# Maxima subtracted with masked rows as the stationary operand, and the first group's start reordered

## The chip, the cores and the metric

The kernel runs on one core of one Trainium2 chip. The metric is the device time of one execution in microseconds (us), the median over several runs. The core has five engines that run their own queues side by side and meet in semaphores: TensorE (PE, with its weight loads listed apart as PEld), VectorE (DVE), ScalarE (ACT), GpSimd (POOL) and SyncE (SP), which here only starts transfers.

## What is computed

The input is x of 32 sequences of 128 tokens by 128 features, and a side input of the same shape. Four residual layers follow. Only layer 1 is touched in its arithmetic; layers 2 and 3 are mixtures of feed-forward experts.

```python
x = x + lora(x, language)                     # layer 0
# layer 1: 16 heads of 8; a query attends to the keys of x and to itself
query = side + b_self
key   = concatenate([x + b_prev, side + b_self]);  value = concatenate([x, side])
score_prev = einsum('bhqd,bhkd->bhqk', q, k[:, :, :l1]) * SCALE   # masked past seq_len -> -inf
score_self = (q * k[:, :, l1:]).sum(-1) * SCALE
weights = softmax(concatenate([score_prev, score_self], -1))
x = x + (weights[..., :-1] @ v[:, :, :l1] + weights[..., -1:] * v[:, :, l1:]) @ Wo + bo
x = x + sum_of(expert(type), shared0, shared1) * softmax(gate)            # layer 2
x = x + sum_of(two experts, shared0, shared1, shared2) * softmax(gate)    # layer 3
```

## The kernel before

Sequences are worked on in eight groups of four (NB = 4). A group's layers 0 and 1 are called "attention" here, its layers 2 and 3 "feed-forward". Each engine walks the same written lists of steps and carries out those steps for which it has a handler. START holds attention of group 0 and the preparation of the weights. SECOND holds feed-forward of group 0 with attention of group 1 woven in, STEADY is the same for the six pairs that follow, and LAST is feed-forward of the last group alone. In SECOND, STEADY and LAST the lists are keyed by the feed-forward unit u (32 units of a group, 12 of layer 2 and 20 of layer 3): a step at 4.5 stands between units 4 and 5 on every engine. So the order is written by hand, and an engine that waits holds everything behind it.

The attention steps, for sequence b of the group (four in a group):

- `S` (lines 648 to 658): raw scores in fp32, four matmuls, one for each group g of 32 partitions (four heads). Each contracts over 32 rows and writes 512 columns into a PSUM bank of its own. For group 0 the scores of odd b go to the other four banks.
- `M` (1107 to 1111): the maximum over keys, by VectorE out of PSUM, two halves for each sequence, eight for a group.
- `mexp`, `mt`: ScalarE spreads the maxima to 8 columns a head (897), TensorE transposes them (664), and VectorE takes the maximum with the query's score on itself (1118) into `mt`.
- `m_heads` (889 to 892): ScalarE makes four masked, negated copies of `mt`, 128 x 512 each. `q_heads` (1101) are four masked copies of q by VectorE.
- `E` (666 to 681): the scores again, transposed: four fp32 matmuls at line 675 and, into the same banks, four fp32r matmuls at line 680 with `ones` as the stationary operand and `m_heads` as the moving one, 512 columns each. This subtracts the maxima.
- `X` (882 to 887): ScalarE's exp out of PSUM, two halves for each sequence. `AV` (683 to 696): weights times values. `fin` and `rec`: VectorE's sums and reciprocals for a pair of sequences. `att` (POOL) and `wo` (TensorE, 702) end the attention.

`E` of the next sequence waits for `X` of the one before, as both use the same four banks. One group has four `E`, so there are 32 in all, 4 in START and 28 in SECOND and STEADY.

The shared experts' weights (five pairs of matrices, e = 0 to 4) are each split into a high part (`high_w`, ScalarE, 128 x 1024) and a low part (`split_w`, VectorE, line 1054 ff., listed under line 969). They are staged in the buffers `ring[0..4]`, through which the other experts' weights later stream, so the first fetch into ring n waits for `split_w` n. e = 0 and 1 belong to layer 2, e = 2 to 4 to layer 3. In START the five `high_w` stand among the maxima, `split_w` 0 and 1 in the middle of the exps, and `split_w` 2, 3 and 4 behind `wo`. `weights` is a chain of small operations on the gates (VectorE, then one exp by ScalarE, then VectorE). `lora1`/`lora2` are layer 0 of the next group, and `proj` are its q, k and v projections.

Of the kernel before, what the change touches and what calls it, by code (L numbers as in the profile page):

```python
# [23 lines left out]
ALU = mybir.AluOpType  # L24
# [7 lines left out]
P = 128  # L32
NB = 4
# [78 lines left out]
def heads(step, name):  # L112

    return [step(name, jj) for jj in range(J)]
# [3 lines left out]
         a("lora2"), a("split_x"), a("biases"), a("proj"), a("self"), p("load"),  # L118
         a("S", 0), a("S", 1), a("M", 0), a("M", 1), a("S", 2), a("M", 2), a("M", 3), a("S", 3), a("M", 4), a("M", 5),
         *[a("high_w", e) for e in range(5)], a("M", 6), a("M", 7), a("mexp"), *heads(a, "q_heads"), a("mt"), *heads(a, "m_heads"), a("self_sub"), a("self_w"),  # L120
         a("E", 0), a("X", 0), a("X", 1), a("E", 1), a("AV", 0), a("weights"), a("X", 2), a("X", 3), a("split_w", 0), a("split_w", 1),
         a("E", 2), a("AV", 1), a("fin", 0), a("rec", 0), a("rec", 1), a("X", 4), a("X", 5),
         a("E", 3), a("AV", 2), a("X", 6), a("X", 7), a("att", 0), a("AV", 3), a("fin", 1),
         a("rec", 2), a("rec", 3), a("att", 1), p("load_s"), a("wo"), a("split_w", 2), a("split_w", 3), a("split_w", 4), p("lora1")]
# [3 lines left out]
     4: [a("self")], 5: [a("S", 0), a("M", 0)], 5.5: [a("M", 1)], 6.5: [a("q_heads", 0), a("q_heads", 1)],  # L128
     8: [a("S", 1), a("M", 2)], 8.5: [a("M", 3)], 9.5: [a("q_heads", 2), a("q_heads", 3)],
     10.75: [a("S", 2)], 11: [f("hid", 0), f("logit", 0), a("M", 4), f("soft", 0), a("M", 5), f("mix2"), a("S", 3)],  # L130
     12: [a("M", 6)], 12.5: [a("M", 7)], 13.5: [a("mexp")], 14: [f("split3")], 14.5: [a("mt")], 15: heads(a, "m_heads"),
# [12 lines left out]
     6.5: [a("mt"), l("mix3", 3)], 7: [a("q_heads", 2), a("q_heads", 3), a("m_heads", 0), a("m_heads", 1)],  # L144
     7.5: [a("m_heads", 2), a("m_heads", 3), a("self_sub")],
# [19 lines left out]
def cond_resid_kernel(nc, xT, sT, lens, labels, langs, loraA, loraBe, wqkvo, vecs, shared, experts2,  # L165
# [8 lines left out]
    with ExitStack() as ctx:  # L174
# [38 lines left out]
        ones = sb("ones", [P, P], F32R)  # L213
# [43 lines left out]
        m_heads = sb("m_heads", [P, J, NB, P], F32R)  # L257
# [47 lines left out]
        pe_s = sem("pe_s")  # L305
        pe_mt = sem("pe_mt")
# [12 lines left out]
        act_m_heads = sem("act_m_heads")  # L319
# [46 lines left out]
        LATE_CONSTS = [(gv[:], gate_vecs), (g1_sb[:], g1), (g2_sb[:], g2r), (gw1_sb[:], gw1), (gw2_sb[:], gw2r)]  # L366

# [75 lines left out]
        def _(sp):  # L443
# [5 lines left out]
            def stage(i, _):  # L449

                for dst, src in LATE_CONSTS:
                    sp.dma_start(dst, src).then_inc(late_in, 16)
                for e in range(NS):
                    sp.dma_start(ring[:, e], shared[:, e]).then_inc(stage_in, 16)

            def split_w(i, e):
                sp.wait_ge(tables_in, 16 * len(TABLES))
                sp.wait_ge(setup_dve, 2 + e)
                for n in range(e, RING if e == NS - 1 else e + 1):
                    fetch(0, n)  # L460
# [136 lines left out]
        def _(pe):  # L597
# [48 lines left out]
            def S(i, b):  # L646
                if b == 0:
                    wait(pe, dve_k_heads, i + 1)
                    wait(pe, act_self, i + 1)
                    wait(pe, act_proj, 5 * i + 5)  # L650
                elif isinstance(i, int) and i == 0:
                    wait(pe, dve_max, 2 * (b - 1))
# [5 lines left out]
                last.then_inc(pe_s, 1)  # L658

# [6 lines left out]

            def E(i, b):
                if b == 0:
                    wait(pe, dve_q_heads, J * (i + 1))
                    wait(pe, dve_max, 8 * (i + 1))  # L670
                else:
                    wait(pe, act_exp, 8 * i + 2 * b)
                for g in range(G):
                    rows = slice(J * DH * g, J * DH * (g + 1))
                    nc.tensor.matmul(bank_a[g], keys[rows, b], q_heads[rows, :, b, :], start=True, stop=False)  # L675
                if b == 0:
                    wait(pe, act_m_heads, J * (i + 1))
                for g in range(G):
                    rows = slice(J * DH * g, J * DH * (g + 1))
                    last = nc.tensor.matmul(bank_a[g], ones[rows], m_heads[rows, :, b, :], start=False, stop=True)  # L680
                last.then_inc(pe_st, 1)

            def AV(i, b):
                wait(pe, act_exp, 8 * i + 2 * b + 2)
                wait(pe, pool_vpad, NB * i + b + 1)
                if b == 0:
                    wait(pe, dve_mt, i + 1)
# [16 lines left out]
            def f1(j, u):  # L704
# [4 lines left out]
                if isinstance(j, int) and j == 0 and u == SHARED2_FIRST:  # L709
                    pe.wait_ge(setup_act, 2 + NS)  # L710
                    pe.wait_ge(setup_dve, 1 + NS)
# [108 lines left out]
            run({"biases": biases, "lora1": lora1, "lora2": lora2, "proj": proj, "self": self_, "S": S, "mt": mt_, "E": E,  # L820
# [5 lines left out]
        def _(act):  # L826
# [7 lines left out]
            def natural_(i, _):  # L834
                act.wait_ge(setup_nat, 2)
                nc.scalar.activation(w_hi[:, 0], wn[:, 0], ACT.Copy, scale=SCALE)
                high(w_hi[:, 1], wn[:, 1]).then_inc(setup_act, 1)
                high(w_hi[:, 2], wraw[:, 2])
                high(ones[:], all_sum).then_inc(setup_act, 1)
# [49 lines left out]
            def m_heads_(i, jj):  # L889
                wait(act, dve_mt, i + 1)  # L890
                nc.scalar.activation(flat(m_heads[:, jj]), flat(mt).bitcast(F32), ACT.Copy,
                                     scale=max_mask[:, jj:jj + 1]).then_inc(act_m_heads, 1)
# [35 lines left out]
            def f2(j, u):  # L928
# [4 lines left out]
                wait(act, pe_f2, UNITS * j + u + 1)  # L933

# [19 lines left out]
            def split3(j, _):  # L954
# [5 lines left out]
                 "self": self_, "m_heads": m_heads_, "mexp": mexp, "self_w": self_w, "X": X, "split2": split2,  # L960
# [5 lines left out]
        def _(dve):  # L966
# [148 lines left out]
            def mt_(i, _):  # L1115
                wait(dve, pe_mt, i + 1)
                wait(dve, act_self, i + 1)
                nc.vector.tensor_tensor(flat(mt), bank_v, flat(s_self), ALU.max).then_inc(dve_mt, 1)

# [128 lines left out]
            run({"natural": natural_, "biases": biases, "lora1": lora1, "split_s": split_s, "lora2": lora2, "split_x": split_x, "proj": proj, "q_heads": q_heads_, "M": M, "mt": mt_,  # L1248
# [78 lines left out]
```

## Time and profile before

| | us |
|---|---|
| median of 3 runs | 695.27 (694.37 to 695.59) |
| the profiled execution | 694.41 |
| its span in the trace | 692.6 |
| TensorE busy | 640.0 (92%) |
| VectorE busy | 413.1 (60%) |
| ScalarE busy | 334.3 (48%) |
| GpSimd busy | 134.4 (19%) |

The time of the profiled execution is 1.8 us above its span, which is what lies around it. A matmul's duration in the trace runs from its issue to the modelled end of its drain, and neighbours overlap. What a matmul costs the stream is therefore the distance from its start to the start of the next. An fp32 matmul shows as two records, an fp32r one as one.

### The profile page before, as it was taken

The numbers are of one execution on the slowest core, as the hardware profiler recorded it, in microseconds if no ns is written. First come the engines' busy times: TensorE is split into PE (matmuls) and PEld (weight loads), VectorE is DVE, ScalarE is ACT, GpSimd is POOL, SyncE is SP. The second block draws the span as 40 slices with busy tenths as digits, with TensorE's granted clock in tenths as the row PEclk, the third lists the DMA queues.
The fourth block names the chain that finished last, engine by engine and source line by source line (L and its number), as shares of the span: only waits on it lengthen the run. The fifth ranks groups of instructions, "written<-read, shape, count | busy, mean of one in ns | idle before, by whom it ended". The sixth has DMA issues, their size and how long they took to land.

```text
span 692.6 us, 12359 instructions
## 1 busy us (share of the span) xinstructions
PE 640.0 (92%) x4618; PEld 471.4 (68%) x4618; DVE 413.1 (60%) x835; ACT 334.3 (48%) x533; POOL 134.4 (19%) x197
## 2 busy tenths in 40 slices
PE   5564979999999999999999999999999999999996
PEld 3232848756687676876687675877677675979794
DVE  4766473586576575666666675665756575642425
ACT  2461426542744447363744537363654537444342
POOL 1111101013400260011500151010600142005000
PEclk9867989999999999999999999999999999999999
DMA  7013504202135030611225030620316030423200
GB/s 261 0 62 97 178 0 154 91 16 86 68 98 163 0 135 18 218 43 59 93 90 171 1 122 32 194 65 32 123 62 198 1 122 17 163 82 123 70 9 16
DMA packets 20003, 61.16 MB, mean 88 GB/s; under 512 B 3236, under 2 KB 3688, under 8 KB 19944
## 3 DMA queue, kind: packets, MB, share of 16 engines
q1 hardware_dynamic: 19224, 60.05, 26.5%
q8 instruction: 38, 0.62, 0.4%
q10 hardware_dynamic: 720, 0.32, 0.2%
q14 instruction: 21, 0.17, 0.1%
HBM read 58.26 MB, written 2.10 MB: 87 GB/s over the span
## 4 chain that ended last, share of the span: by engine, by line
PE 83%; DVE 12%; ACT 2%; issue 2%; DMA 1%; POOL 0%; ACTq 0%; DVEq 0%
PE banks L589 13%; PE banks L737 12%; PE banks L594 11%; PE banks L761 11%; PE banks L590 11%; PE banks L675 5%; PE banks L657 5%; PE banks L695 4%; DVE m_nat L1111 4%; PE banks L783 2%; DVE q_heads L1104 2%; PE banks L702 1%; PE banks L680 1%; PE banks L638 1%; PE banks L619 1%
## 5 line engine op out<-in xcount | busy, mean ns | idle before, releaser
L1157 DVE SCALAR_TENSOR_TENSOR h_lo<-banks,h_hi 128x512 fp32r<-128x512 f32 x160 | 110.4, 690 | 140.0 <-ACT h_hi L925 139.1
L925 ACT ACTIVATE h_hi<-banks 128x512 fp32r<-128x512 f32 x160 | 95.5, 597 | 116.6 <-PE banks L594 112.6
L737 PEld LDWEIGHTS banks<-x,ring 128*128 128x128 f32 x768 | 95.0, 195 | 16.9 <-issue 9.2
L737 PE MATMUL banks<-x,ring 128*128 128x128 f32 x768 | 105.1, 283 | 0.8 <-DVE x L1245 0.8
L761 PE MATMUL banks<-h_ex,ring 128*128 128x128 f32 x768 | 104.3, 279 | 0.0
L761 PEld LDWEIGHTS banks<-h_ex,ring 128*128 128x128 f32 x768 | 95.4, 193 | 4.9 <-ACT h_ex L922 1.4
L1111 DVE TENSOR_REDUCE m_nat<-banks 128x8 f32<-128x1024 f32 x64 | 76.5, 1216 | 12.3 <-PE banks L657 12.1
L922 ACT ACTIVATE h_ex<-banks,wab_g 128x512 f32<-128x512 f32 x64 | 44.1, 688 | 80.1 <-PE banks L737 80.0
L886 ACT ACTIVATE probs<-banks 128x1024 f32<-128x1024 f32 x64 | 63.8, 1024 | 29.3 <-PE banks L680 29.3
L589 PE MATMUL banks<-x_hi,sh_hi 128*128 128x512 f32 (+1 forms) x168 | 74.1, 441 | 0.0
L589 PE MATMUL banks<-h_hi,sh_hi 128*128 128x512 f32 x160 | 71.5, 447 | 0.1
L594 PE MATMUL banks<-h_lo,sh_hi 128*128 128x512 f32 x160 | 65.1, 407 | 1.8 <-DVE h_lo L1157 1.8
L594 PE MATMUL banks<-x_lo,sh_hi 128*128 128x512 f32 (+1 forms) x168 | 64.9, 387 | 0.0
L590 PE MATMUL banks<-x_hi,sh_lo 128*128 128x512 f32 (+1 forms) x168 | 64.8, 386 | 0.0
L590 PE MATMUL banks<-h_hi,sh_lo 128*128 128x512 f32 x160 | 62.8, 392 | 0.0
L589 PEld LDWEIGHTS banks<-h_hi,sh_hi 128*128 128x128 f32 x160 | 30.0, 187 | 32.1 <-ACT outs L937 12.3
L657 PE MATMUL banks<-k_heads,q 32*128 32x512 f32 x256 | 38.1, 669 | 11.1 <-DVE m_nat L1111 10.3
L675 PE MATMUL banks<-q_heads,keys 32*128 32x512 f32 x256 | 38.4, 670 | 6.8 <-DVE q_heads L1104 3.6
L925 ACT ACTIVATE h_ex<-banks 128x512 f32<-128x512 f32 x32 | 19.1, 597 | 52.3 <-PE banks L737 52.3
L564 POOL TENSOR_TENSOR kf<-s,k_self 128x256 f32<-128x256 f32 x16 | 11.7, 730 | 168.2 <-DVE k_self L1144 168.2
L937 ACT ACTIVATE outs<-banks 128x512 f32<-128x512 f32 x54 | 32.2, 597 | 23.3 <-PE banks L594 17.7
L589 PEld LDWEIGHTS banks<-x_hi,sh_hi 128*128 128x128 f32 x168 | 31.7, 189 | 16.4 <-issue 9.0
(160 smaller groups left out, 896.3 us busy)
## 6 DMA issues: line engine op xcount, KB each, us to landing
ring<-experts SPq DMA_DIRECT2D x96, 512.0 KB, 4.0
ring<-shared SPq DMA_DIRECT2D x5, 512.0 KB, 5.9
x<-xT SPq DMA_DIRECT2D x8, 256.0 KB, 3.0
s<-sT SPq DMA_DIRECT2D x8, 256.0 KB, 3.6
out<-x SPq DMA_DIRECT2D x7, 256.0 KB, 2.1
const<-consts ACTq DMA_DIRECT2D x1, 257.5 KB, 3.4
wraw<-wqkvo SPq DMA_DIRECT2D x1, 256.0 KB
gw_sb<-gw SPq DMA_DIRECT2D x1, 256.0 KB, 3.7
```

The source lines that it names most:

```text
L589: nc.tensor.matmul(out_ap, a_hi, b_hi, start=start, stop=False)
L590: nc.tensor.matmul(out_ap, a_lo, b_hi, start=False, stop=False)
L594: return nc.tensor.matmul(out_ap, a_hi, b_lo, start=False, stop=stop)
L657: last = nc.tensor.matmul(scores(i, b)[:, g], q[rows, b], k_heads[rows, :, b, :], start=True, stop=True)
L675: nc.tensor.matmul(bank_a[g], keys[rows, b], q_heads[rows, :, b, :], start=True, stop=False)
L737: last = nc.tensor.matmul(bank[:, cc * P:cc * P + P], ring[:, n % RING, cc * P:cc * P + P], src, start=True, stop=True)
L761: last = nc.tensor.matmul(bank[:, c * P:c * P + P], ring[:, n % RING, F + cc * P:F + cc * P + P], h_ex[:, u % 2, cc], start=(cc == 0 and o ...
L886: nc.scalar.activation(probs[:, b % 3, two].rearrange("p g j t -> p g (j t)"), bank_s[:, two], ACT.Exp).then_inc(act_exp, 1)
L922: nc.scalar.activation(dst, bank_h[u % 2], ACT.Relu, scale=wab_g[:, o - SUMMED, c:c + 1]).then_inc(act_unit, 1)
L925: nc.scalar.activation(dst, bank_h[u % 2], ACT.Relu).then_inc(act_unit, 1)
L1111: nc.vector.tensor_reduce(m_nat[:, b, heads], scores(i, b)[:, 2 * half:2 * half + 2].rearrange("p g (j t) -> p (g j) t", j=J), AXX, ALU.ma ...
L1157: nc.vector.scalar_tensor_tensor(h_lo[:, u % 2], bank_h[u % 2], 0.0, h_hi[:, u % 2].bitcast(F32), ALU.max, ALU.subtract).then_inc(dve_lo, 1)
```

## The change

Four things are changed.

1. `m_heads`, its ScalarE step and `ones` are gone. A constant `max_rows` (128 x 4 x 128, one value of the mask along each row) is made once by ScalarE. In `E` the fp32r part now has `max_rows[rows, jj]` as the stationary operand and `mt[rows, b]` as the moving one: sixteen matmuls of 128 columns each instead of four of 512. It waits for `mt` instead of for `m_heads`.
2. For group 0 `S` is replaced by `half`, of two matmuls each, and the chain from maxima to `mt` is done for sequences 0 and 1 apart from 2 and 3 (`pair_exp`, `pair_t`, `pair_max`). `E` 0 waits for the first pair, `E` 2 for the second. The first group's `q_heads` are made by ScalarE (`first_q`), behind the projections, instead of by VectorE, behind the maxima.
3. `high_w` and `split_w` of e = 2, 3 and 4 move from START to units 2.5 to 14 of SECOND. e = 3 and 4 are staged in `outs`, e = 2 in ring 5, so rings 2 to 4 are free at once and are fetched behind `split_w` 1.
4. Waits follow: the first shared unit of each matrix waits for its own split, and ScalarE's copies into `outs` tiles wait until what is staged there is read.

```diff
-         a("S", 0), a("S", 1), a("M", 0), a("M", 1), a("S", 2), a("M", 2), a("M", 3), a("S", 3), a("M", 4), a("M", 5),
-         *[a("high_w", e) for e in range(5)], a("M", 6), a("M", 7), a("mexp"), *heads(a, "q_heads"), a("mt"), *heads(a, "m_heads"), a("self_sub"), a("self_w"),
+         a("lora2"), a("split_x"), a("biases"), a("proj"), a("self"), p("load"), *heads(a, "first_q"),
+         *[a("half", k) for k in range(4)], a("M", 0), a("half", 4), a("M", 1), a("half", 5), a("high_w", 0), a("high_w", 1),
+         a("M", 2), a("M", 3), a("pair_exp", 0), a("pair_t", 0), a("half", 7), a("M", 4), a("pair_max", 0), a("half", 6),
+         a("M", 5), a("E", 0), a("X", 0), a("M", 7), a("X", 1), a("M", 6),
+         a("pair_exp", 1), a("E", 1), a("pair_t", 1), a("pair_max", 1), a("self_sub"), a("X", 2), a("X", 3),
+         a("AV", 0), a("E", 2), a("self_w"), a("X", 4), a("weights"),
+         a("split_w", 0), a("split_w", 1), a("AV", 1), a("fin", 0), a("rec", 0), a("rec", 1), a("X", 5),
...
-         a("rec", 2), a("rec", 3), a("att", 1), p("load_s"), a("wo"), a("split_w", 2), a("split_w", 3), a("split_w", 4), p("lora1")]
+         a("rec", 2), a("rec", 3), a("att", 1), p("load_s"), a("wo"), p("lora1")]
...
+     2.5: [f("high_w", 2)], 4: [a("self")], 4.5: [f("split_w", 2)], 5: [a("S", 0), a("M", 0)], 5.5: [a("M", 1)], 6.5: [a("q_heads", 0), a("q_heads", 1)],
+     7: [f("high_w", 3)], 7.5: [f("split_w", 3)], 8: [a("S", 1), a("M", 2)], 8.5: [a("M", 3)], 9.5: [a("q_heads", 2), a("q_heads", 3)],
...
             def E(i, b):
...
-                if b == 0:
-                    wait(pe, act_m_heads, J * (i + 1))
-                for g in range(G):
-                    rows = slice(J * DH * g, J * DH * (g + 1))
-                    last = nc.tensor.matmul(bank_a[g], ones[rows], m_heads[rows, :, b, :], start=False, stop=True)
+                if b == 0 and i == 0:
+                    pe.wait_ge(dve_pair, 1)
+                elif b == 0 or (b == 2 and i == 0):
+                    wait(pe, dve_mt, i + 1)
+                for jj in range(J):
+                    for g in range(G):
+                        rows = slice(J * DH * g, J * DH * (g + 1))
+                        last = nc.tensor.matmul(bank_a[g][:, jj * P:jj * P + P], max_rows[rows, jj], mt[rows, b],
+                                                start=False, stop=(jj == J - 1), skip_group_check=True)
```

On TensorE in START, from the first group's scores to its third `E` (L657/L679 scores, L664/L698 transposes of the maxima, L675/L713 and L680/L722 the two parts of `E`), before:

```order
L657 MATMUL banks<-k_heads,q 128x512 x16
L664 MATMUL banks<-const,m_exp 128x128 x4
L675 MATMUL banks<-q_heads,keys 128x512 x4
L680 MATMUL banks<-m_heads,ones 128x512 x4
L675 MATMUL banks<-q_heads,keys 128x512 x4
L680 MATMUL banks<-m_heads,ones 128x512 x4
L695 MATMUL banks<-probs,vpad 32x128 x16
L675 MATMUL banks<-q_heads,keys 128x512 x4
```

and in the changed kernel:

```order
L679 MATMUL banks<-k_heads,q 128x512 x12
L698 MATMUL banks<-const,m_exp 128x128 x2
L679 MATMUL banks<-k_heads,q 128x512 x4
L713 MATMUL banks<-q_heads,keys 128x512 x4
L722 MATMUL banks<-mt,max_rows 128x128 x16
L713 MATMUL banks<-q_heads,keys 128x512 x4
L722 MATMUL banks<-mt,max_rows 128x128 x16
L698 MATMUL banks<-const,m_exp 128x128 x2
L740 MATMUL banks<-probs,vpad 32x128 x16
L713 MATMUL banks<-q_heads,keys 128x512 x4
```

Each `E` goes from 8 to 20 matmuls, and the first two `E` stand ahead of the second pair's transposes.

On VectorE behind the first group's attention (`rec`, then `x<-banks,bias,x` which is x2, then the splits and layer 0 of group 1), before:

```order
L1144 RECIPROCAL k_self<-k_self 128x128 x2
L1151 SCALAR_TENSOR_TENSOR x<-banks,bias,x 128x512
L969 TENSOR_TENSOR sh_lo<-ring,sh_hi 128x1024 x3
L1057 COPY hot_g<-lang_hot 128x4
L1058 COPY len_g<-lens_f 128x4
L1060 COPY adapt<-hot_g 4x512
L1063 TENSOR_TENSOR adapt<-banks,hot_g 64x512
```

and in the changed kernel:

```order
L1207 RECIPROCAL k_self<-k_self 128x128 x2
L1214 SCALAR_TENSOR_TENSOR x<-banks,bias,x 128x512
L1111 COPY hot_g<-lang_hot 128x4
L1112 COPY len_g<-lens_f 128x4
L1114 COPY adapt<-hot_g 4x512
L1117 TENSOR_TENSOR adapt<-banks,hot_g 64x512
```

The three splits are gone from between x2 and `adapt`, which TensorE's `lora2` waits for. Two of them now stand among the maxima of group 1 in SECOND (VectorE of the changed kernel; `h_lo` is the low part of the shared hidden units):

```order
L1220 SCALAR_TENSOR_TENSOR h_lo<-banks,h_hi 128x512
L1023 TENSOR_TENSOR sh_lo<-ring,sh_hi 128x1024
L1220 SCALAR_TENSOR_TENSOR h_lo<-banks,h_hi 128x512
L1167 TENSOR_REDUCE m_nat<-banks 128x8 x2
L1220 SCALAR_TENSOR_TENSOR h_lo<-banks,h_hi 128x512
L1158 TENSOR_SCALAR q_heads<-q,head_mask 128x512 x2
L1220 SCALAR_TENSOR_TENSOR h_lo<-banks,h_hi 128x512
L1023 TENSOR_TENSOR sh_lo<-outs,sh_hi 128x1024
L1220 SCALAR_TENSOR_TENSOR h_lo<-banks,h_hi 128x512
L1167 TENSOR_REDUCE m_nat<-banks 128x8 x2
```

They are at units 4.5 and 7.5; the third stands at 14, ahead of `mt`.

## Rows read from the trace of the kernel before

**Rows 1.** The page's part 1: engine, busy us, share, instructions.

```profile
PE 640.0 (92%) x4618; PEld 471.4 (68%) x4618; DVE 413.1 (60%) x835; ACT 334.3 (48%) x533; POOL 134.4 (19%) x197
```

**Rows 2.** Windows: stretch, length, busy us of each engine, granted clock, DMA.

```profile
60.00:75.00 15.00, 11.45 (x44) 7.79 (x44) 8.94 (x12) 3.93 (x7) 1.27 (x1) 0.69 0.52 172
...
240.00:320.00 80.00, 78.51 (x581) 57.52 (x579) 50.11 (x97) 41.78 (x67) 17.77 (x25) 1.00 0.28 90
```

**Rows 3.** Timeline of PE in STEADY: start, us, engine, line, operation [idle before].

```profile
166.14 1.14 PE L657 MATMUL banks<-k_heads,q 32*128 32x512 f32 x8
167.21 0.40 PE L816 MATMUL banks<-weighed,const 128*128 128x16 f32 x2
...
185.01 1.14 PE L675 MATMUL banks<-q_heads,keys 32*128 32x512 f32 x8
185.57 0.81 PE L680 MATMUL banks<-m_heads,ones 32*128 32x512 f32 x4
186.31 0.50 PE L589 MATMUL banks<-x_hi,sh_hi 128*128 128x512 f32 x1
```

**Rows 4.** Timeline of PEld, the weight loads of that same `E`.

```profile
185.00 0.31 PEld L675 LDWEIGHTS banks<-q_heads,keys 32*128 32x128 f32 x8 [0.36 <-ACT probs L886]
185.54 0.20 PEld L680 LDWEIGHTS banks<-m_heads,ones 32*128 32x128 f32 x4 [0.22 <-issue]
```

**Rows 5.** Timeline of PE in LAST: short fp32 matmuls, and fp32r matmuls of four columns.

```profile
602.71 1.06 PE L761 MATMUL banks<-h_ex,ring 128*128 128x128 f32 x8
603.61 1.06 PE L737 MATMUL banks<-x,ring 128*128 128x128 f32 x8
...
635.06 0.25 PE L589 MATMUL banks<-x_hi,sh_hi 128*128 128x4 f32 x1
635.17 0.25 PE L590 MATMUL banks<-x_hi,sh_lo 128*128 128x4 f32 x1
```

**Rows 6.** Timeline of all engines in START, from the maxima to `wo`.

```profile
23.59 9.18 DVE L1111 TENSOR_REDUCE m_nat<-banks 128x8 f32<-128x1024 f32 x8 [3.11 <-PE banks L657]
34.64 0.69 DVE L1118 TENSOR_TENSOR mt<-banks,s 128x512 fp32r<-128x512 f32 x1 [0.29 <-PE banks L664]
35.37 2.56 ACT L891 ACTIVATE m_heads<-mt,max_mask 128x512 fp32r<-128x512 f32 x4 [1.93 <-DVE mt L1118]
38.83 1.94 ACT L886 ACTIVATE probs<-banks 128x1024 f32<-128x1024 f32 x2 [0.38 <-PE banks L680]
40.65 0.21 ACT L843 ACTIVATE gv<-gv 128x12 f32<-128x12 f32 x1
43.82 2.36 DVE L969 TENSOR_TENSOR sh_lo<-ring,sh_hi 128x1024 fp32r<-128x1024 f32 x2
47.81 0.48 DVE L1127 TENSOR_SCALAR k_self<-banks,half_mask 128x256 f32<-128x256 f32 x1 [1.64 <-PE banks L695]
53.33 0.48 DVE L1127 TENSOR_SCALAR k_self<-banks,half_mask 128x256 f32<-128x256 f32 x1 [1.10 <-PE banks L695]
58.59 2.08 PE L702 MATMUL banks<-kf,wraw 128*128 128x512 f32 x2 [5.33 <-POOL kf L564]
```

**Rows 7.** Timeline of all engines from `wo` to group 1's projections.

```profile
61.37 3.48 DVE L969 TENSOR_TENSOR sh_lo<-ring,sh_hi 128x1024 fp32r<-128x1024 f32 x3
66.44 0.68 DVE L1063 TENSOR_TENSOR adapt<-banks,hot_g 64x512 f32<-64x512 f32 x1
67.18 2.07 PE L619 MATMUL banks<-adapt,lora_be 68*128 68x512 f32 x2 [3.55 <-DVE adapt L1063]
69.04 1.91 PE L737 MATMUL banks<-x,ring 128*128 128x128 f32 x8
70.75 1.92 PE L761 MATMUL banks<-h_ex,ring 128*128 128x128 f32 x8
73.35 0.48 PE L589 MATMUL banks<-x_hi,w_hi 128*128 128x512 f32 x1
```

**Rows 8.** Waits of PE between 150 and 640 us: total us, times, longest.

```profile
PE banks L675 <- DVE q_heads L1104: 3.6, 6, 0.6
```

**Rows 9.** Timeline of DVE in SECOND, around units 7 to 9.

```profile
88.29 0.68 DVE L1157 SCALAR_TENSOR_TENSOR h_lo<-banks,h_hi 128x512 fp32r<-128x512 f32 x1
89.50 0.69 DVE L1157 SCALAR_TENSOR_TENSOR h_lo<-banks,h_hi 128x512 fp32r<-128x512 f32 x1 [0.53 <-ACT h_hi L925]
```

More of the change, by code:

```diff
@@ L130 @@
      10.75: [a("S", 2)], 11: [f("hid", 0), f("logit", 0), a("M", 4), f("soft", 0), a("M", 5), f("mix2"), a("S", 3)],
-     12: [a("M", 6)], 12.5: [a("M", 7)], 13.5: [a("mexp")], 14: [f("split3")], 14.5: [a("mt")], 15: heads(a, "m_heads"),
+     12: [a("M", 6)], 12.5: [a("M", 7)], 13.5: [a("mexp")], 12.75: [f("high_w", 4)], 14: [f("split3"), f("split_w", 4)], 14.5: [a("mt")],
      15.5: [a("self_sub")], 16.5: [a("self_w")], 17: [a("E", 0), a("X", 0)], 17.5: [a("X", 1)],
@@ L256, in cond_resid_kernel @@
         q_heads = sb("q_heads", [P, J, NB, P])
[L257 removed]
+        max_rows = sb("max_rows", [P, J, P], F32R)
         vpad = sb("vpad", [P, NB, G, J, J * DH])
@@ L458, in split_w @@
                 sp.wait_ge(setup_dve, 2 + e)
-                for n in range(e, RING if e == NS - 1 else e + 1):
+                for n in ((0,), (1, 2, 3, 4), (RING - 1,), (), ())[e]:
                     fetch(0, n)
@@ L658, in S, with half @@
                 last.then_inc(pe_s, 1)
+            def half(i, k):
+                b, upper = divmod(k, 2)
+                if k == 0:
+                    pe.wait_ge(dve_k_heads, 1)
+                    pe.wait_ge(act_self, 1)
+                    pe.wait_ge(act_proj, 5)
+                wait(pe, dve_max, (0, 0, 0, 0, 1, 2, 3, 4)[k])
+                if k == 6:
+                    pe.wait_ge(dve_pair, 1)
+                for g in (2 * upper, 2 * upper + 1):
+                    rows = slice(J * DH * g, J * DH * (g + 1))
+                    last = nc.tensor.matmul(scores(i, b)[:, g], q[rows, b], k_heads[rows, :, b, :], start=True, stop=True)
+                last.then_inc(pe_half, 1)
             def mt_(i, _):
@@ L818, in logit @@
                                  start=True, stop=True).then_inc(pe_logit, 1)
-            run({"biases": biases, "lora1": lora1, "lora2": lora2, "proj": proj, "self": self_, "S": S, "mt": mt_, "E": E,
+            run({"biases": biases, "lora1": lora1, "lora2": lora2, "proj": proj, "self": self_, "S": S, "half": half, "mt": mt_, "pair_t": pair_t, "E": E,
                  "AV": AV, "wo": wo, "f1": f1, "f2": f2, "hid": hid_, "tok_h": tok_h, "tok_o": tok_o,
@@ L887, in X, with first_q, pair_exp @@
                                      ACT.Exp).then_inc(act_exp, 1)
[L889 to L892, printed above, removed]
+            def first_q(i, jj):
+                nc.scalar.activation(flat(q_heads[:, jj]), flat(q), ACT.Copy,
+                                     scale=head_mask[:, jj:jj + 1]).then_inc(act_first_q, 1)
+            def pair_exp(i, c):
+                wait(act, dve_max, 4 * (c + 1))
+                two = slice(2 * c, 2 * c + 2)
+                nc.scalar.activation(m_exp[:, two].rearrange("p b h d -> p (b h) d"),
+                                     m_nat[:, two].rearrange("p b h -> p (b h)").unsqueeze(2).broadcast_to([P, 2 * H, DH]),
+                                     ACT.Copy).then_inc(act_mexp if c else act_pair, 1)
             def mexp(i, _):
@@ L1246, in mix_bank @@
                                                    ALU.mult, ALU.add).then_inc(done, 1)
-            run({"natural": natural_, "biases": biases, "lora1": lora1, "split_s": split_s, "lora2": lora2, "split_x": split_x, "proj": proj, "q_heads": q_heads_, "M": M, "mt": mt_,
+            run({"natural": natural_, "biases": biases, "lora1": lora1, "split_s": split_s, "lora2": lora2, "split_x": split_x, "proj": proj, "q_heads": q_heads_, "M": M, "mt": mt_, "pair_max": pair_max,
                  "fin": fin, "rec": rec, "wo": wo,
```

77 lines of the change are left out of this document (52 added, 25 removed).

## The prediction

> **What bounds the kernel now.** I read the page's busy shares first, then the windows, then the timeline of single stretches. TensorE is busy 640.0 of 692.6 us [rows 1]. The windows say where the rest lies: in the middle of the run TensorE is busy 78.5 of 80 us at the full clock of 2.4 GHz, while around 60 to 75 us it is busy 11.5 of 15 at a mean clock of 0.69 of it [rows 2]. So there are two regimes. In SECOND and STEADY each microsecond added to TensorE's stream is a microsecond of the run, and time taken off another engine is worth only what TensorE waits for it. In START the end is set by chains across engines, and there a shorter chain is a gain one for one. The change puts work on TensorE in the first regime and shortens chains in the second, so the forecast is a difference of two terms.
>
> **Term 1: the sixteen narrow matmuls in the 28 `E` outside START.** First what is there now. `S`, which is the fp32 part alone, takes 1.07 us from its start to the next operation's (166.14 to 167.21), and a whole `E` takes 1.30 (185.01 to 186.31) [rows 3]. The four fp32r matmuls of 512 columns therefore cost 0.23 us together. They run side by side, one on each group of 32 rows, and a 128-column piece of them streams in 0.06. The same number of columns is streamed afterwards, in four rounds of four, so if only streaming counted the cost would be nothing. But each round now needs its own four weight loads of 128 columns. A load costs 0.11 us of spacing: two fp32r matmuls of only four columns follow each other at 635.06 and 635.17, where nothing but the load can set the pace [rows 5]. Are the loads of four row groups side by side? In the `E` shown, four are done in 0.20 us, and eight, two rounds, in 0.31 [rows 4]: a round adds 0.11, and four loads within a round cost about the same as one. The second round's loads also end inside the first round's matmuls of the same row groups (all eight are done 0.31 us after the start, the matmuls run for over 1 us), so loading goes on beneath the stream. With that, the first round's loads stay hidden behind the fp32 part as they are now, and the other three set the pace: 3 x 0.11 + 0.06 = 0.39 instead of 0.23, so 0.16 more for each `E`, and 28 x 0.16 = 4.5 us. The ends are 0 (streaming alone) and the rivals below.
>
> The Trainium skill ("TensorE: Matmul & The Clock Gate", Part 3, The mechanism) says that a weight load overlaps matmuls in flight only when its row group is another one. By that rule each round is load plus stream; the row with eight loads speaks against it, and what it would cost is worked out as the first rival.
>
> **What the lost `m_heads` gives back in the 28.** Nothing, I think. The four copies take some 2.5 us of ScalarE a group, 2.56 in START [rows 6], but TensorE's wait at `E` in the steady part is for VectorE's `q_heads`, 0.6 us six times [rows 8], and that work does not change. ScalarE has about half of its time free [rows 2]. The upper bound of this gain is 3.6 us, if all of that wait were due to ScalarE's queue; no row says so, and I take 0.
>
> **Term 2a: START up to `wo`.** VectorE's eight maxima run without a gap, 9.18 us or 1.15 each, from 23.59. They stay the pace, as half the matmuls on half the row groups finish no sooner than all. Then come, one after the other, spreading, transposes, `mt` (34.64), four `m_heads` (35.37 to 37.9) and the end of `E` 0, and the first exp starts at 38.83 [rows 6]. In the changed order four maxima end at 28.2; the pair's spreading and transposes hide behind the fifth (29.3); `mt` of a pair takes under 0.5 (29.8), the sixth maximum ends at 30.9, and `E` 0 then takes 1.30 + 0.16. The first exp starts at 32.5, 6.3 earlier. `first_q` and two `high_w` on ScalarE (2.6 us by the `m_heads` row and some 3) hide behind the maxima, from 22.3 to 28.2; if they did not, the pair would be late by the excess.
>
> Most of these 6.3 us are lost again on VectorE. Its chain `weights` waits for one small exp on ScalarE, which ran at 40.65. In the new order it stands behind the fifth exp half. That is ready at: exps 32.5 to 34.4, `E` 1 to 35.9, exps to 37.9, `E` 2 to 39.4, fifth half to 40.4. So the small exp runs at about 40.5, just as now, and the two splits behind it again run from 43.8 to 46.2 [rows 6]. What is gained is that the values are then already there. `fin` of the first pair waited until 47.81 for `AV`, and would start at 46.2, 1.6 earlier. `fin` of the second pair waited another 1.10 [rows 6] and will not wait. So `wo` starts 2.7 us earlier, at 55.9 instead of 58.59. Ends: 1.2 less if one `E` falls into the half clock, as the first did, and 6.3 if the small exp is early.
>
> **Term 2b: from `wo` to group 1's projections.** Now 73.35 - 58.59 = 14.8 us [rows 6, 7]. VectorE puts three splits, 3.48 us, between x2 and `adapt`, and TensorE stands 3.55 us waiting for `adapt` [rows 7]. The splits go. `adapt` then waits for `lora1`'s matmul, which ends before layer 2's first unit does, so the wait is about 0.2 and 3.3 are gained. The rest is clock. `lora2`, one unit and one second matmul at 67.18, 69.04 and 70.75 took 2.07, 1.91 and 1.92 us, behind the long wait, where the same shapes take 1.06 at 2.4 GHz [rows 5, 7]. They ran at 1.2 GHz. With no idle stretch ahead of them the clock stays up, and about 0.9 each is gained, 2.6 together. Term 2b is 5.9 us, with 3.3 as the lower end. The transfers into rings 1 to 4 start behind `split_w` 1, at 46, instead of 2 to 5 at 63, so they are no limit. Term 2 is 2.7 + 5.9 = 8.6 us; its ends are 4.8 and 12.
>
> **Term 3: the moved splits in SECOND.** Three `high_w` of 1.0 and three `split_w` of 1.16 us (3.48 / 3). The first and third fall into idle time of VectorE of over 1.5 us. The second, at 7.5, meets 0.53 us of idle time ahead of the next `h_lo` [rows 9] and waits for its `high_w` as well, so `h_lo` and the two maxima behind it come 0.6 later. TensorE's second matmul of that unit has about half of that as slack. I take 0.3; ends 0 and 2.
>
> **The sum.** On the profiled execution: 694.41 - 8.6 + 4.5 + 0.3 = 690.6. That execution lies 0.9 below the median 695.27; the same difference of 3.8 from the median gives 691.5, which I forecast.
>
> **The rivals.**
>
> *Loads that wait for the matmuls of their own rows.* Each round is then 0.11 + 0.06, four are 0.68 instead of 0.23, so 0.45 for each `E` and 12.6 us. Time: 695.27 - 8.6 + 12.6 + 0.3 = 699.6, slower. For it: weight loads and matmuls of 32 rows change hands every 0.06 us here, which the trace shows nowhere. Against it: eight loads in 0.31 us [rows 4]. The point from which the change loses is (8.6 - 0.3) / 28 = 0.30 us for each `E`.
>
> *Narrow fp32r runs at the pace of fp32.* All fp32r rows in the trace have 512 columns or four, none 128. Four fp32 matmuls of 128 columns take 0.90 us (602.71 to 603.61) [rows 5], 0.22 each. Four rounds at that pace are 0.90 instead of 0.23: 0.67 for each `E`, 18.8 us, time 705.8. For it: nothing but the missing row. Against it: the type sets the pace at 512 columns.
>
> *START's gain does not come.* The clock falls again, or another operand (the exp halves, a split) becomes late on VectorE: the lower ends 1.5 and 3.3. Time 695.27 - 4.8 + 4.5 + 0.3 = 695.3, no change.
>
> *Loads wholly hidden.* Cost 0, time 687.0.
>
> **How the numbers follow.** The forecast, with a cost of 0.1 to 0.25 us for each `E`, has a chance of 0.50 and its own range 689 to 694. Loads hidden 0.07, serial loads 0.14, pace of fp32 0.15, START's gain missing 0.14. Leaving out the fp32 case and a little on either side, the range that should hold the time 8 times in 10 is 687 to 700. A measurement of this kernel can tell about 0.2%, 1.4 us, from no change. Faster by more than that: nearly all of 0.50, the 0.07 and a little of the missing gain, 0.57. Within it: most of the missing gain, 0.13. Slower: serial loads and fp32 pace, 0.30.
>
> **What would show it.** In the changed kernel's timeline: the distance from the start of an `E` to the next operation's, 1.46 (forecast), 1.30 (hidden), 1.75 (serial) or 1.97 (fp32 pace); the first exp at 32.5, the small exp at 40.5, `wo` at 55.9; TensorE's first projection of group 1 at 64.7, `lora2` of 1.1 and not 2.07 us; the wait for `q_heads` unchanged at 0.6. Wrong would be an `E` above 1.60, or a projection start later than 69.

## The result, and the profile of the changed kernel

Over 20 runs of each, the changed kernel takes 693.20 us and the kernel before 694.64. The ratio is 0.9984, with a 95% interval of 0.9976 to 0.9991, so it is 1.1 us faster (0.6 to 1.7). That is inside the 0.2% that I called no change. The forecast was 3.8 us faster. The profiled execution of the changed kernel has a span of 691.0 us, against 692.6. A trace shows one execution: the spans of the twenty lie between 690.7 and 693.1. Of the runs below, one execution of e10 took 794.77 us at a mean granted clock of 0.751, where every other one lies at 0.967 or above; it counts in the median of the table and not in the ratio.

The page's part 1 of the changed kernel, which answers to [rows 1]:

```profile
PE 643.6 (93%) x5002; PEld 485.7 (70%) x5002; DVE 409.8 (59%) x832; ACT 319.5 (46%) x506; POOL 134.1 (19%) x197
```

TensorE has 384 more matmuls and 3.6 us more work, and ScalarE has 14.8 us less. The timeline of PE in STEADY shows an `E` at 2.4 GHz (start, us, engine, line, operation):

```profile
185.00 1.14 PE L713 MATMUL banks<-q_heads,keys 32*128 32x512 f32 x8
185.56 0.97 PE L722 MATMUL banks<-mt,max_rows 32*128 32x128 f32 x16
186.46 0.83 PE L828 MATMUL banks<-outs,g_sb 128*128 128x4 f32 x6
```

From 185.00 to 186.46 are 1.46 us, against 1.30 in [rows 3]. This is the forecast to the hundredth. The waits of PE in the steady part keep their value for `q_heads`, as in [rows 8]:

```profile
PE banks L713 <- DVE q_heads L1158: 3.5, 6, 0.6
```

START is where the forecast and the trace part. Timeline of all engines, which answers to [rows 6] and [rows 7]:

```profile
23.50 2.00 PE L679 MATMUL banks<-k_heads,q 32*128 32x512 f32 x16 [0.73 <-issue]
...
31.99 0.55 PEld L713 LDWEIGHTS banks<-q_heads,keys 32*128 32x128 f32 x6 [0.60 <-issue]
32.04 1.87 PE L713 MATMUL banks<-q_heads,keys 32*128 32x512 f32 x6
...
34.64 1.94 ACT L931 ACTIVATE probs<-banks 128x1024 f32<-128x1024 f32 x2 [4.91 <-PE banks L722]
...
36.63 1.79 PE L713 MATMUL banks<-q_heads,keys 32*128 32x512 f32 x8 [2.04 <-ACT probs L931]
...
39.20 1.94 ACT L931 ACTIVATE probs<-banks 128x1024 f32<-128x1024 f32 x2 [2.32 <-PE banks L722]
...
43.69 0.20 ACT L887 ACTIVATE gv<-gv 128x12 f32<-128x12 f32 x1
...
46.85 2.36 DVE L1023 TENSOR_TENSOR sh_lo<-ring,sh_hi 128x1024 fp32r<-128x1024 f32 x2
...
49.13 0.48 DVE L1190 TENSOR_SCALAR k_self<-banks,half_mask 128x256 f32<-128x256 f32 x1
...
53.44 0.38 DVE L1190 TENSOR_SCALAR k_self<-banks,half_mask 128x256 f32<-128x256 f32 x1
...
58.60 2.08 PE L747 MATMUL banks<-kf,wraw 128*128 128x512 f32 x2 [9.09 <-POOL kf L573]
...
64.34 1.02 PE L628 MATMUL banks<-adapt,lora_be 68*128 68x512 f32 x2
...
67.80 0.48 PE L598 MATMUL banks<-x_hi,w_hi 128*128 128x512 f32 x1
```

Absolute times in START need care. The first scores started at 23.50 here and at 22.39 before:

```profile
22.39 2.00 PE L657 MATMUL banks<-k_heads,q 32*128 32x512 f32 x16 [0.73 <-issue]
```

Little that the change moves is on the path to this point: the targets of three transfers, and ScalarE's small copy into `ones`, which is gone. In twelve profiled executions it lay at 22.39 and 23.02 with the old START (before, e1) and at 22.38 to 23.88 with the new one, so the same edit gives both ends, and most of the difference is chance. That a few tenths belong to the edit can't be ruled out. I therefore measure from the first scores. The first exp is 11.1 us behind them instead of 16.4, which is 5.3 gained. The small exp is 20.2 behind instead of 18.3, so it is later. `wo` is 35.1 behind instead of 36.2, 1.1 gained. From `wo` to group 1's projections it takes 9.2 us instead of 14.8, 5.6 gained.

The windows of the changed kernel show the clock (stretch, length, busy us of PE, PEld, DVE, ACT, POOL, granted clock, DMA share, GB/s):

```profile
20.00:30.00 10.00, 6.62 (x37) 2.74 (x35) 6.18 (x7) 7.15 (x11) 2.87 (x12) 1.00 0.00 0
30.20:33.50 3.30, 3.30 (x17) 2.19 (x18) 2.90 (x5) 0.00 (x0) 0.00 (x0) 0.50 0.03 5
33.70:36.90 3.20, 1.16 (x26) 1.01 (x22) 0.94 (x1) 2.24 (x3) 0.00 (x0) 1.00 0.01 3
37.10:40.30 3.20, 3.20 (x38) 2.01 (x34) 0.48 (x2) 1.10 (x2) 0.00 (x0) 0.50 0.00 0
```

Both of the first two `E` fell for the most part into stretches at 1.2 GHz. From the start of an `E` to its exp it took 34.64 - 31.99 = 2.65 us (its first weight load stands at 31.99) and 39.20 - 36.63 = 2.57, instead of the 1.5 that I counted. This is how this execution fell out. In that of e8 (below), whose START is the same, the stretch from 33.70 to 36.50 is at the half clock too, and `wo` is 36.8 us behind the first scores. The projections are then 44.8 us behind them, against 44.3 here, as `wo` to the projections takes 8.0 us instead of 9.2.

In SECOND the second moved split stands where it was expected. Timeline of DVE, answering to [rows 9]:

```profile
82.76 0.68 DVE L1220 SCALAR_TENSOR_TENSOR h_lo<-banks,h_hi 128x512 fp32r<-128x512 f32 x1
83.48 1.23 DVE L1023 TENSOR_TENSOR sh_lo<-outs,sh_hi 128x1024 fp32r<-128x1024 f32 x1
84.62 0.69 DVE L1220 SCALAR_TENSOR_TENSOR h_lo<-banks,h_hi 128x512 fp32r<-128x512 f32 x1
```

From group 1's projections to its last scores it takes 97.66 - 67.80 = 29.9 us, against 102.78 - 73.35 = 29.4 before. The moved splits cost 0.4 us. These are the rows of PE, of the kernel before and of the changed one:

```profile
102.78 2.09 PE L657 MATMUL banks<-k_heads,q 32*128 32x512 f32 x8 [3.35 <-DVE m_nat L1111]
```

```profile
97.66 2.09 PE L664 MATMUL banks<-k_heads,q 32*128 32x512 f32 x8 [3.35 <-DVE m_nat L1167]
```

### The profile page after: what moved, and what is told of

Read it like the earlier page. It is cut to its first block, busy times and chain, and to the rows that moved or that the text cites. A ratio compares the mean times of both kernels' runs of the same rounds, so it can differ in the third digit from the quotient of the medians.

```text
span 691.0 us, 13110 instructions
## 1 busy us (share of the span) xinstructions
PE 643.6 (93%) x5002; PEld 485.7 (70%) x5002; DVE 409.8 (59%) x832; ACT 319.5 (46%) x506; POOL 134.1 (19%) x197
## 4 chain that ended last, share of the span: by engine, by line
PE 83%; DVE 12%; issue 2%; ACT 2%; DMA 1%; POOL 0%; ACTq 0%; DVEq 0%
PE banks L598 13%; PE banks L782 13%; PE banks L603 11%; PE banks L806 11%; PE banks L599 11%; PE banks L713 5%; PE banks L664 4%; PE banks L740 4%; DVE m_nat L1167 3%; PE banks L828 2%; PE banks L722 2%; DVE q_heads L1158 2%; PE banks L747 1%; PE banks L647 1%; PE banks L653 1%
## 5 line engine op out<-in xcount | busy, mean ns | idle before, releaser
L931 ACT ACTIVATE probs<-banks 128x1024 f32<-128x1024 f32 x64 | 63.8, 1024 | 44.8 <-PE banks L722 44.8
L713 PE MATMUL banks<-q_heads,keys 32*128 32x512 f32 x256 | 38.2, 659 | 6.7 <-DVE q_heads L1158 3.5
L603 PEld LDWEIGHTS banks<-h_lo,sh_hi 128*128 128x128 f32 x160 | 30.0, 188 | 16.8 <-DVE h_lo L1220 10.8
```

The source lines that it names most:

```text
L603: return nc.tensor.matmul(out_ap, a_hi, b_lo, start=False, stop=stop)
L931: nc.scalar.activation(probs[:, b % 3, two].rearrange("p g j t -> p g (j t)"), bank_s[:, two], ACT.Exp).then_inc(act_exp, 1)
```

## The experiments

My theory is that the two large terms are both real, + 4.5 us for the narrow matmuls and some - 6 for START, and that START gave less than forecast because VectorE's queue behind the small exp hangs on the first two `E`, which ran at the half clock. The rivals are that the narrow matmuls cost less or more than their distance shows, that VectorE's moved work costs the same wherever it stands, and that the clock has no part in it. Every ratio is against the kernel before, in runs on the same chip. The chips differ from row to row, so ratios are compared and not times. The difference of two ratios is uncertain by 1 to 2 us.

| | us | ratio to before, 95% interval |
|---|---|---|
| changed kernel | 693.20 | 0.9984 (0.9976 to 0.9991) |
| e1_new_e | 697.63 | 1.0046 (1.0031 to 1.0061) |
| e2_old_e_later | 688.56 | 0.9919 (0.9904 to 0.9934) |
| e4_splits_back | 697.68 | 1.0044 (1.0027 to 1.0060) |
| e5_gates_early | 689.98 | 0.9937 (0.9922 to 0.9952) |
| e6_halves_twice | 691.77 | 0.9952 (0.9941 to 0.9964) |
| e7_halved_matmuls | 709.31 | 1.0220 (1.0196 to 1.0244) |
| e8_rows_in_turn | 697.68 | 1.0042 (1.0028 to 1.0057) |
| e9_both | 685.29 | 0.9863 (0.9849 to 0.9877) |
| e10_both_filled | 683.41 | 0.9847 (0.9827 to 0.9866) |
| e11_both_filled_twice | 682.34 | 0.9833 (0.9815 to 0.9851) |

**e1, the new `E` alone.** The kernel before with this edit, `max_rows` made ahead of `high_w` 0 and the `m_heads` steps out:

```diff
-                    wait(pe, act_m_heads, J * (i + 1))
-                for g in range(G):
-                    last = nc.tensor.matmul(bank_a[g], ones[rows], m_heads[rows, :, b, :], start=False, stop=True)
+                    wait(pe, dve_mt, i + 1)
+                for jj in range(J):
+                    for g in range(G):
+                        last = nc.tensor.matmul(bank_a[g][:, jj * P:jj * P + P], max_rows[rows, jj], mt[rows, b], ...)
```

> The kernel before with the sixteen narrow matmuls in every E, and nothing else of the change. Theory (weight loads pace the rounds): the distance from the start of an E to the next operation is 1.46 us in the steady part instead of 1.30, 28 times 0.16 = 4.5 us, less about 2 in START, where E 0 no longer waits for four masked copies: 694.6 + 4.5 - 2 = 697. Rival (the narrow matmuls cost little, and the missing gain lies in START alone): 692.5 to 693.

It is slower by 0.46%, 3.2 us (2.2 to 4.2), where the theory said 2.4 and the rival a gain. Alone, this part of the change loses. The 2 us that I gave it back in START did not come: `wo` is 58.80 - 23.02 = 35.8 us behind the first scores, only 0.4 less than before, though the first exp comes 1.4 earlier. Its `E` takes 1.46 us (timeline of PE, e1_new_e):

```profile
190.39 1.14 PE L674 MATMUL banks<-q_heads,keys 32*128 32x512 f32 x8
190.95 0.97 PE L680 MATMUL banks<-mt,max_rows 32*128 32x128 f32 x16
191.85 0.83 PE L784 MATMUL banks<-outs,g_sb 128*128 128x4 f32 x6
```

**e2, all but the new `E`.** The changed kernel, where groups 1 to 7 keep `ones` and `m_heads`:

```diff
+                if i:
+                    if b == 0:
+                        wait(pe, act_m_heads, J * i)
+                    for g in range(G):
+                        last = nc.tensor.matmul(bank_a[g], ones[rows], m_heads[rows, :, b, :], start=False, stop=True, ...)
+                    last.then_inc(pe_st, 1)
+                    return
```

> The changed kernel with the old E (ones, four masked copies) for groups 1 to 7; group 0 keeps the new one. Theory: 693.2 - 28 x 0.16 = 688.7. Rival (TensorE absorbs the narrow matmuls in waits it has anyway): 693.2, no change.

It came out at 688.56, and its ratio is lower than the changed kernel's by 0.0065, 4.5 us (some 3.3 to 5.7). That is 28 times 0.16. The traces of the two kernels say the same: from group 2's first `E` to group 7's it is 575.51 - 181.43 = 394.08 us before and 574.22 - 176.96 = 397.26 in the changed kernel, 3.18 more for 20 `E`, 0.16 each. The rival, that TensorE absorbs the narrow matmuls in waits, falls.

**e7, each narrow matmul cut in two.** The same columns, 32 matmuls instead of 16, in groups 1 to 7:

```diff
-                        last = nc.tensor.matmul(bank_a[g][:, jj * P:jj * P + P], max_rows[rows, jj], mt[rows, b], ...)
+                        last = nc.tensor.matmul(bank_a[g][:, jj * P:jj * P + P // 2], max_rows[rows, jj], mt[rows, b, 0:P // 2], ...)
+                    for g in range(G):
+                        last = nc.tensor.matmul(bank_a[g][:, jj * P + P // 2:jj * P + P], max_rows[rows, jj], mt[rows, b, P // 2:P], ...)
```

> The changed kernel with each narrow matmul of groups 1 to 7 cut into two of 64 columns, 32 instead of 16, the same columns in all. Theory (each round of four is paced by its weight loads, 0.11 us): seven loads and a stream of 0.03 are 0.80 instead of 0.39, so the distance from the start of an E to the next operation goes from 1.46 to 1.87 us and the time up by 28 x 0.41 = 11.5 us, to 704.7. Rival (a fixed cost of the new form, not of each load): 1.46 us and 693.2. Rival (loads do not overlap the stream): the same rise, as the stream is unchanged, but then with a base of 0.68.

The timeline of PE shows each round of four by itself:

```profile
178.76 1.14 PE L713 MATMUL banks<-q_heads,keys 32*128 32x512 f32 x8 [0.60 <-DVE q_heads L1164]
179.32 0.61 PE L722 MATMUL banks<-mt,max_rows 32*128 32x64 f32 x4
179.75 0.29 PE L727 MATMUL banks<-mt,max_rows 32*128 32x64 f32 x4
179.87 0.29 PE L722 MATMUL banks<-mt,max_rows 32*128 32x64 f32 x4
179.98 0.29 PE L727 MATMUL banks<-mt,max_rows 32*128 32x64 f32 x4
...
180.65 0.50 PE L598 MATMUL banks<-h_hi,sh_hi 128*128 128x512 f32 x1
```

Rounds come every 0.11 us (179.75, 179.87, 179.98), although each streams only 64 columns. The `E` takes 1.89 us, and 1.87 was expected. So a round costs 0.11 us whether it streams 128 columns or 64, and the columns do not set it. The issue of single matmuls does not set it either: the four of a round last 0.29 us together, where one alone lasts 0.27 (median of line 727), so they start within 0.02 us of each other. What is left is one weight load, or another fixed cost of a matmul on its rows; e7 adds both in step and does not tell them apart. Were a load held until the stream of its own rows has ended, each of the eight rounds would be 0.11 + 0.03, and the `E` some 2.2 us, an estimate. It is 1.89. The Trainium skill ("TensorE: Matmul & The Clock Gate", Part 3, The mechanism) says that a load overlaps matmuls in flight only where its row group differs from theirs. With 1.89 us, the trace does not agree.

By the ratios the total rose by 16.4 us over the changed kernel, of which 28 x 0.43 = 12 are the matmuls. In its profiled execution, part of the surplus is a stretch at the half clock in the middle of the run (windows of e7_halved_matmuls):

```profile
340.00:354.00 14.00, 13.12 (x178) 9.16 (x178) 4.09 (x10) 8.99 (x13) 1.56 (x2) 1.00 0.11 36
354.50:361.00 6.50, 6.50 (x79) 4.98 (x75) 4.64 (x18) 1.02 (x1) 0.00 (x0) 0.50 0.00 0
```

That costs about half of its length, 3.3 us (an estimate: the same work at 2.4 GHz would take half as long). Whether the other executions had it too is not known.

**e8, the rows in turn.** The four matmuls of one row group follow each other:

```diff
-                for jj in range(J):
-                    for g in range(G):
+                for gj in range(J * G):
+                    for g, jj in [(gj // J, gj % J) if i else (gj % G, gj // G)]:
```

> The changed kernel with the sixteen narrow matmuls of groups 1 to 7 in another order: the four of one row group one after the other, then the next row group, instead of one of each row group in turn. Theory (four loads for different row groups run side by side, and a load waits only until the matmul before it on the same rows has started): the sixteen loads of a row group's own sequence come 0.11 apart unless later row groups start meanwhile; if matmuls are issued strictly in order, the E grows from 1.46 to about 16 x 0.11 + 1.07 = 2.8 us and the time by some 37 us; if the queue lets other row groups overtake, it stays at 1.46 and 693.2.

```profile
186.41 1.14 PE L713 MATMUL banks<-q_heads,keys 32*128 32x512 f32 x8
186.97 1.09 PE L722 MATMUL banks<-mt,max_rows 32*128 32x128 f32 x16
187.99 0.83 PE L828 MATMUL banks<-outs,g_sb 128*128 128x4 f32 x6
```

This timeline of PE gives 1.58 us, only 0.12 more than with the rows mixed, and 28 times that are 3.4 of the 4.0 us by which the ratio rose. Of the two outcomes on record it is near the second. So the four row groups still run beside each other almost fully and are not held to the written order. In that order, the estimate on record was 2.8 us. The trace does not name the row group of a matmul, so this rests on the duration.

**e4, the splits back behind `wo`.**

```diff
-         a("rec", 2), a("rec", 3), a("att", 1), p("load_s"), a("wo"), p("lora1")]
+         a("rec", 2), a("rec", 3), a("att", 1), p("load_s"), a("wo"), a("split_w", 2), a("split_w", 3), a("split_w", 4), p("lora1")]
```

`high_w` 2 to 4 go behind `X` 7 in START, and all six steps leave SECOND.

> The changed kernel with the three VectorE splits back between wo and layer 0 of group 1 (their ScalarE halves at the end of START). Theory: the 5.5 us by which group 1's projections came nearer to wo go again, 693.2 + 5.5 = 698.7, of which 3.5 are the splits and 2 the half clock on the matmuls behind the wait. Rival (only the splits count): 696.5. Second rival (VectorE is the bound in SECOND too, so the work costs the same wherever it stands): 693.

It is 4.2 us slower than the changed kernel by the ratios, with an uncertainty of about 1.2. From `wo` to the projections it is 74.48 - 59.98 = 14.5 us again, 5.3 more. Timeline of PE, e4_splits_back:

```profile
59.98 2.08 PE L747 MATMUL banks<-kf,wraw 128*128 128x512 f32 x2 [9.09 <-POOL kf L573]
...
68.67 2.08 PE L628 MATMUL banks<-adapt,lora_be 68*128 68x512 f32 x2 [3.99 <-DVE adapt L1117]
...
74.48 0.48 PE L598 MATMUL banks<-x_hi,w_hi 128*128 128x512 f32 x1
```

The wait of 3.99 us and the half clock behind it are back together. The second rival, VectorE as the bound wherever the work stands, falls. The time does not tell the theory (698.7) clearly from the rival that counts the splits alone (696.5); the duration of 2.08 us does, against 1.02, for the execution that was profiled. That one took 699.04 us. Four of the nine lie at 698.9 to 699.1 with a mean clock of 0.971, and five at 695.9 to 697.7 with 0.976 to 0.978. So the half clock behind the wait may not have come every time, and what it costs on average is open.

**e5, the gate chain early.**

```diff
-         a("pair_exp", 1), a("E", 1), a("pair_t", 1), a("pair_max", 1), a("self_sub"), a("X", 2), a("X", 3),
-         a("AV", 0), a("E", 2), a("self_w"), a("X", 4), a("weights"),
+         a("weights"), a("pair_exp", 1), a("E", 1), a("pair_t", 1), a("pair_max", 1), a("self_sub"), a("X", 2), a("X", 3),
+         a("AV", 0), a("E", 2), a("self_w"), a("X", 4),
```

> The changed kernel with the chain of small gate operations moved ahead of the second pair's maxima, where VectorE stood idle for 5.2 us. Theory (in START VectorE's queue behind the small exp at 43.7 us decides when wo starts): fin of the first pair starts right behind its AV, that of the second pair right behind AV 3, wo some 3.8 us earlier, 689.4. Rival (the half clock on the Es sets the end of the exps and with it wo): wo moves by under 1 us, 692.5 to 693.

The ratio is 0.0047 lower than the changed kernel's, 3.3 us. Timeline of all engines, e5_gates_early:

```profile
22.86 2.00 PE L679 MATMUL banks<-k_heads,q 32*128 32x512 f32 x16 [0.73 <-issue]
...
36.85 0.21 ACT L887 ACTIVATE gv<-gv 128x12 f32<-128x12 f32 x1
...
45.02 0.48 DVE L1190 TENSOR_SCALAR k_self<-banks,half_mask 128x256 f32<-128x256 f32 x1 [0.70 <-PE banks L740]
...
50.70 0.48 DVE L1190 TENSOR_SCALAR k_self<-banks,half_mask 128x256 f32<-128x256 f32 x1 [1.19 <-PE banks L740]
...
55.97 2.08 PE L747 MATMUL banks<-kf,wraw 128*128 128x512 f32 x2 [5.33 <-POOL kf L573]
```

`fin` waits for `AV` again, 0.70 and 1.19 us, instead of standing in VectorE's queue. `wo` is 33.1 us behind the first scores, 2.0 less than in the changed kernel. So VectorE's queue behind the small exp did decide where `wo` starts, and now the exps and `AV` do.

The clock took a worse course here than in the changed kernel's trace, so 2.0 us is too little. The trace of e8 has the old place of the gate chain and almost the same course: its first and third exps start at 35.05 and 39.91, those of e5 at 35.02 and 39.89. Timeline of PE, e8_rows_in_turn:

```profile
22.88 2.00 PE L679 MATMUL banks<-k_heads,q 32*128 32x512 f32 x16 [0.73 <-issue]
...
59.70 2.07 PE L747 MATMUL banks<-kf,wraw 128*128 128x512 f32 x2 [9.10 <-POOL kf L573]
```

There `wo` is 36.8 us behind the first scores, against 33.1: 3.7 us for the gate chain at an equal clock, where 3.8 was expected.

**e6, two halves computed twice.** This fills TensorE's idle time and changes no value:

```diff
-                for g in (2 * upper, 2 * upper + 1):
+                for g in (2 * upper, 2 * upper + 1) * (2 if k in (4, 5) else 1):
```

> The changed kernel with the fifth and sixth half of the first group's scores computed twice (the same result into the same bank), which fills TensorE's idle time ahead of E 0 and changes no data. Theory (the first two Es ran at the half clock, and all of the small exp, the splits and wo stands behind them): the granted clock stays at full through the first E, the small exp comes 1 to 2 us earlier, wo too, 691.5. Rival (the clock has no part in where wo starts): the same 693.2, or later by what the extra matmuls hold up.

More work made it faster, 0.9952 against 0.9984, 2.2 us. Windows of e6_halves_twice, and its `wo`:

```profile
31.00:37.30 6.30, 4.27 (x56) 2.25 (x52) 3.52 (x4) 2.24 (x3) 0.00 (x0) 1.00 0.02 4
37.50:40.80 3.30, 3.30 (x38) 2.09 (x42) 1.94 (x4) 2.57 (x3) 1.40 (x2) 0.50 0.00 0
...
57.77 2.08 PE L747 MATMUL banks<-kf,wraw 128*128 128x512 f32 x2 [9.09 <-POOL kf L573]
```

The clock stayed full through both of the first `E`, which took 1.60 and 1.58 us to their exps instead of 2.65 and 2.57, and `wo` is 57.77 - 23.88 = 33.9 us behind the first scores instead of 35.1. The half clock on the first two `E` was the reason for about 1.2 us in the trace; it then fell on the third, which took 2.03. The other 1.0 us lies behind `wo`, where the projections follow after 8.2 us instead of 9.2. That stretch takes 8.0 to 9.2 us in the seven traces that leave it as it is (the changed kernel, e2 and e5 to e9), so this part may be chance.

**e9, both: the old `E` later and the gate chain early.** Its edits are those of e2 and e5.

> The changed kernel with the old E for groups 1 to 7 and with the chain of gate operations moved ahead of the second pair's maxima. Theory (the two effects stand in different stretches and add): 693.2 - 4.6 - 3.2 = 685.4. Rival (both take the same time away): 688.

It came out at 685.29, and the effects add. **e10** puts four matmuls, whose result nobody reads, into TensorE's wait for `wo`:

```diff
                 last.then_inc(pe_av, 1)
+                for _ in range(4 if (i, b) == (0, 3) else 0):
+                    nc.tensor.matmul(bank_a[3][:], wraw[:, 3], flat(x1), start=True, stop=True)
```

> e9_both with four idle fp32 matmuls of 128 x 512 (their result is overwritten unread) behind the last AV of group 0, where TensorE waits over 5 us for wo's operand. Theory (wo and lora1 run at the half clock because of that wait): they take 1.1 instead of 2.1 us each and group 1's projections come about 2 us earlier, 685.3 - 2 = 683.3. Rival (other operands are then late, or the fillers run into wo's time): 685.3 or more.

Timeline of PE, e10_both_filled:

```profile
49.94 3.70 PE L757 MATMUL banks<-x,wraw 128*128 128x512 f32 x8
55.34 1.13 PE L762 MATMUL banks<-kf,wraw 128*128 128x512 f32 x2 [1.71 <-POOL kf L577]
56.40 1.07 PE L626 MATMUL banks<-x,lora_a 128*64 128x512 f32 x2
```

`wo` and `lora1` now take 1.13 and 1.07 us instead of 2.07 and 1.97 in e9, and from `wo` to the projections it is 6.9 us instead of 9.2. The ratio moves from 0.9863 to 0.9847, in the expected direction, but the intervals overlap, so the gain is shown in the trace and not in the time. **e11** adds the edit of e6.

> e10 with the fifth and sixth half of the first scores computed twice as in e6, so that the clock stays full through the first Es too. Theory: another 1 us less, 682.3. Rival (with the gate chain early, wo hangs on the last AV and the gain is the same 1 to 1.5; or the exps are the pace and nothing comes): 683.3.

It measured 0.9833 against 0.9847 with intervals that overlap, so it tells nothing about its own edit. In its profiled execution the first two `E` ran mostly at the half clock in spite of the doubled halves (2.09 us for the fp32 part of the second, against 1.14):

```profile
35.66 2.09 PE L717 MATMUL banks<-q_heads,keys 32*128 32x512 f32 x8 [2.03 <-ACT probs L947]
```

So filling there does not always hold the clock. Still, e11 has the lowest median here, 1.7% below the kernel before and 1.5% below the changed one.

## Why the forecast was wrong

- **Term 1, the narrow matmuls: right.** Forecast 0.16 us for each `E` and 4.5 in all; measured 0.16 in the trace and 4.5 in the time (e2). That a round costs 0.11 us whatever it streams is shown by e7; that it is the load and no other fixed cost of a matmul is argued. Both rivals on this term fall: serial loads would have given 1.75, the pace of fp32 1.97 us.
- **The lost `m_heads`: right** for the steady part. Nothing came back from ScalarE's 14.8 us, and the wait for `q_heads` is what it was.
- **Term 2a, START up to `wo`: wrong, and the step that failed.** I counted 2.7 us, and the trace has 1.1, measured from the first scores. The step was "the small exp runs at about 40.5, just as now". It came at 43.69, of which 1.1 is the later start of everything and 2.1 are the two `E` at the half clock, 2.65 and 2.57 us where I had 1.5 each. I had named this as an end of the range, for one `E` and 1.2 us, and had put it at none for the forecast, although the changed order leaves TensorE waiting for maxima and exps around both. The mechanism behind the step, that VectorE's queue behind the small exp decides, was right, as e5 shows. That the first trace has 1.1 and not less is luck: in e8's, with the same START and the half clock lasting longer, `wo` is 0.6 us later than before.
- **Term 2b, from `wo` to the projections: right** in mechanism and nearly in size, 5.9 forecast, 5.6 measured. `lora2` ran in 1.02 us and not 2.07 (in the profiled execution of e4 the wait and the half clock are back together). Single traces of this stretch differ by over 1 us.
- **Term 3, the moved splits: right**, 0.3 forecast, 0.4 measured.
- **The sum.** With the measured terms it is 4.5 + 0.4 - 1.1 - 5.6 = -1.8, where the runs give -1.1 (-0.6 to -1.7). The 0.7 us between them stay unexplained; up to the projections, two traces with the same START differ by 0.5. In time, e2 against the kernel before has START and the moved splits by themselves: 5.6 us gained (4.6 to 6.7), where 8.3 were forecast and the terms of the traces make 6.3. The spans of the two profiled executions differ by 1.6 us for another reason: the first scores come 1.1 later in the changed kernel's, and 0.8 comes back at the very end, since from the last `E` to the end it takes 104.9 us instead of 105.7. The edit touches nothing there, and e8 has 105.7 too. The forecast of 3.8 was the difference of 8.6 and 4.8, so a miss of 1.6 in one term was 40% of the result. What was forecast as a clear gain is within 0.2%.

## What to carry to other kernels

When a stationary operand is swapped for many narrow ones, count the matmuls with their weight loads and not the columns: a round of four row groups cost 0.11 us with 128 columns and with 64, and that is paid where TensorE is the bound. Ahead of moving work between engines, look at which small operation a queue hangs on: here moving one chain of tiny operations into an idle stretch brought 3.3 us, three times the whole change. In a stretch of chained waits price TensorE's matmuls at both clocks, and read more than one trace: here the same START put `wo` 35.1 or 36.8 us behind the first scores.

## What was not expected of the hardware

- Work added to TensorE made the kernel faster (e6, 2.2 us). As far as its trace shows, this came through the granted clock.
- The clock fell to 1.2 GHz for over 6.5 us in the middle of the run in e7, where TensorE had been busy 13.1 of the 14 us before and stayed busy throughout.
- Ordering sixteen matmuls by row group instead of mixing the row groups cost only 0.12 us (e8), so the four row groups overlap even when each one's matmuls are written together.
